# A graph network's attention stage: Silu values two chunks ahead, queries copied out first, softmax steps over five slots, messages one slot later

**Profile.** One profiled execution on the slowest core, in us unless ns is written; L12 is line 12 of the kernel. 1 busy time (PEld: TensorE's weight loads), 2 busy tenths in 40 slices (PEclk: granted clock), 3 DMA queues, 4 the chain that ended last, 5 costly groups with the idle time before them and its releaser, 6 DMA issues. The chain is left out here.

```text
span 3684.8 us, 62999 instructions
## 1 busy us (share of the span) xinstructions
PE 2798.7 (76%) x19436; PEld 2042.6 (55%) x19436; DVE 2145.7 (58%) x4031; ACT 1404.1 (38%) x2839; POOL 2199.7 (60%) x1928
## 2 busy tenths in 40 slices
PE   0004899999999999994249999999999999945680
PEld 0002555555555555553248787787788778742440
DVE  2113666666666666642616766777776776763417
ACT  1001444444444444442214544545554554530100
POOL 1052788878778888873047877877787787700000
PEclk9997999989899999997657988888898887887795
DMA  1211222222222222221041222212212121105160
GB/s 47 53 32 63 64 63 64 63 62 63 60 63 64 64 61 64 63 64 42 10 133 67 78 75 76 90 63 79 87 70 83 75 90 63 55 18 184 35 219 18
DMA packets 185461, 256.62 MB, mean 70 GB/s; under 512 B 93833, under 2 KB 148266, under 8 KB 184092
## 3 DMA queue, kind: packets, MB, share of 16 engines
q1 hardware_dynamic: 113292, 196.98, 16.0%
q0 software_dynamic: 71968, 57.04, 7.0%
HBM read 217.35 MB, written 35.66 MB: 69 GB/s over the span
## 5 line engine op out<-in xcount | busy, mean ns | idle before, releaser
L1973 POOL DMA_INDIRECT xa_got<-xa_table,xa_slot x825 | 1009.5, 1224 | 325.7 <-issue 204.6
L2427 POOL TENSOR_SCALAR from_src<-src_row,part 125x512 bf16<-125x512 bf16 (+1 forms) x325 | 487.0, 1499 | 311.3 <-DMA dst_row<-cell_rows 171.4
L2432 POOL TENSOR_SCALAR from_dst<-dst_row,half 128x512 bf16<-128x512 bf16 (+1 forms) x325 | 484.4, 1491 | 0.0
L2327 DVE TENSOR_TENSOR prod<-k_ps,q_cell 128x512 f32<-128x512 f32 (+1 forms) x325 | 214.1, 659 | 434.5 <-PE k_ps L2180 291.1
L2265 ACT ACTIVATE hid<-len_ps,L_gnn_be 128x512 f32<-128x512 f32 (+1 forms) x325 | 215.9, 664 | 615.3 <-PE len_ps L2162 615.0
L2220 PE MATMUL sum_bank<-msg,to_src_f 128*125 128x136 f32 x2450 | 430.4, 326 | 0.0
L2191 PE MATMUL bias_ps<-L_gnn_We_T,hid 128*128 128x8 f32 x2450 | 373.7, 278 | 0.0
L2220 PEld LDWEIGHTS sum_bank<-msg,to_src_f 128*125 128x125 f32 x2450 | 367.8, 220 | 0.0
L2191 PEld LDWEIGHTS bias_ps<-L_gnn_We_T,hid 128*128 128x128 f32 x2450 | 362.7, 226 | 4.7 <-issue 4.7
L1808 ACT ACTIVATE msg<-xa_got 125x384 f32<-125x384 f32 x275 | 143.7, 523 | 472.7 <-DVE xa_got L1902 470.9
L1896 DVE SCALAR_TENSOR_TENSOR efT<-ef_ps,L_gnn_be,gateT 128x375 f32<-128x375 f32 x275 | 166.2, 604 | 244.9 <-PE ef_ps L1711 244.8
(11 more groups left out here) (359 smaller groups left out, 4943.6 us busy)
## 6 DMA issues: line engine op xcount, KB each, us to landing
counts_in<-counts_dram SPq DMA_DIRECT2D x50, 784.0 KB, 4.6
ea<-in_edge_attr_dram SPq DMA_DIRECT2D x275, 93.8 KB
src_row<-cell_rows SPq DMA_DIRECT2D x25, 896.0 KB, 4.4
dst_row<-cell_rows SPq DMA_DIRECT2D x25, 896.0 KB, 6.2
counts_dram<-tally SPq DMA_DIRECT2D x25, 784.0 KB, 3.3
src_row<-cell_rows SPq DMA_DIRECT2D x25, 672.0 KB, 4.1
dst_row<-cell_rows SPq DMA_DIRECT2D x25, 672.0 KB, 5.5
xa_got<-xa_table,xa_slot POOLq DMA_INDIRECT x825, 3.3
```

Of the source, the lines that this page charges most:

```text
L1973: pool.indirect_dma_start(out=xa[:, k, :], out_offset=None, in_=g.xa[:, :], in_offset=bass.IndirectOffsetOnAxis(ap=xa_slot[:, k:k + 1], ax ...
L2427: pool.tensor_scalar(from_src[(b + c) % 2][:, 0:wide(c)], src_row[0:P, span(c)], t["part1"][0:P, 0:1], None, ALU.is_equal).then_inc(src_re ...
L2432: pool.tensor_scalar(from_dst[b][:, span(c)], dst_row[:, span(c)], t["half1"][:, 0:1], None, ALU.is_equal).then_inc(dst_ready, 1)
```

**Timings so far.**

| | us |
|---|---|
| median of 3 runs (3691.20 to 3708.05) | 3695.84 |
| the profiled execution's own time | 3686.56 |
| its span | 3684.80 |
| TensorE matmul busy in the span | 2798.7 (76%) |
| VectorE / ScalarE / GpSimd busy in the span | 2145.7 (58%) / 1404.1 (38%) / 2199.7 (60%) |
| a group's period in the cell stage: issues of the store at L2140, 2600.34, 2654.83 and 2709.31 | 54.49, 54.48 |
| 2040 to 3060, VectorE a chunk: means of L2345, L2346, L2327, L2356, L2335 | 0.672, 0.402, 0.658, 0.650, 0.645 |
| the same stretch, VectorE a group, softmax: means of L2365, L2371, L2376, L2381, L2385, L2387, L2391, L2392 | 0.623, 0.565, 0.550, 0.858, 0.269, 0.475, 0.167, 0.552 |
| the same stretch, GpSimd a chunk: means of L2427, L2432, L2441 | 1.502, 1.494, 0.296 |
| the same stretch: ScalarE's table loads before L2296 (Exp) and before L2265 (Silu), 19 each | 1.283 each |

**Task.**

```python
row, col = (edge_index[0], edge_index[1])
q = (x @ Wq.T + bq).reshape(n, H, HD)
k = (x @ Wk.T + bk).reshape(n, H, HD)
v = (x @ Wv.T + bv).reshape(n, H, HD)
attn = jnp.einsum('ehd,ehd->eh', q[row], k[col]) / math.sqrt(HD)
edge_bias = jax.nn.silu(edge_length @ We1.T + be1) @ We2.T + be2
attn = attn + edge_bias
cut = 0.5 * (jnp.cos(edge_length * math.pi / CUTOFF) + 1.0)
cut = cut * (edge_length < CUTOFF).astype(jnp.float32)
attn = attn * cut
attn_exp = jnp.exp(attn - jnp.max(attn, axis=0, keepdims=True))
attn_sum = jax.ops.segment_sum(attn_exp, row, num_segments=n)
attn = attn_exp / (attn_sum[row] + 1e-08)
out = jax.ops.segment_sum(attn[:, :, None] * v[col], row, num_segments=n)
```

**Change tried.** The stage's lag LATE goes from 4 to 5 slots. The matmul of the edge lengths and the Silu run two chunks ahead (before: one), with three `hid` buffers for two, and after the queries and keys of a slot, not ahead of them; ScalarE copies the queries out first and makes the Silu second. On VectorE `score_first` moves from the end of the last slot to slot 0 of the next group, `score_cut` and `score_gone` to slot 1, the maximum to slot 2, `peak_of_all` (split in two) to slot 3 and `below_peak` to slot 4, inside the slot's own work. The Exp stays in slot LATE - 1, now 4, and comes last in that slot. No operation is added or removed.

```diff
--- before.py
+++ after.py
@@ -2056,7 +2056,7 @@
 
     nc, NB, NW, t = g.nc, g.NB, g.NW, g.t
     NC = -(-NW // CELLS)
-    LATE = 4
+    LATE, AHEAD = 5, 2
     HALF = (NC + 1) // 2
     halves = [(0, HALF), (HALF, NC)]
     cells = lambda c: range(c * CELLS, min((c + 1) * CELLS, NW))
@@ -2072,7 +2072,7 @@
         len_row = sb("len_row", [9, NW * SLOTS], BF16)
         from_src = [sb(f"from_src{b}", [P, CELLS * SLOTS], BF16) for b in two]
         from_dst = [sb(f"from_dst{b}", [SLOTS, NW * SLOTS], BF16) for b in two]
-        hid = [sb(f"hid{b}", [C, CELLS * SLOTS]) for b in two]
+        hid = [sb(f"hid{b}", [C, CELLS * SLOTS]) for b in range(AHEAD + 1)]
         q_sb = [sb(f"q_cell{b}", [SLOTS, CELLS * C]) for b in two]
         prod = sb("prod", [SLOTS, CELLS * C])
         dots, score = sb("dots", [SLOTS, NW, H]), sb("score", [SLOTS, NW, H])
@@ -2106,6 +2106,10 @@
 
         def has(j):
             return not isinstance(j, int) or 0 <= j < NB
+
+        def ahead(j, c):
+            n = j * NC + c + AHEAD
+            return (n // NC, n % NC) if n < NB * NC else None
 
         def steps(j, b):
 
@@ -2188,7 +2192,7 @@
                     wait_count(pe, below_ready, j - 1)
                     pe.matmul(bias_ps[b][:, 0:NW * H], t["ones_b"][:], t["be2_3"][:], start=True, stop=False)
                 for i, v in enumerate(cells(c)):
-                    ins_ = pe.matmul(bias_ps[b][:, v * H:(v + 1) * H], hid[(b + c) % 2][:, i * SLOTS:(i + 1) * SLOTS],
+                    ins_ = pe.matmul(bias_ps[b][:, v * H:(v + 1) * H], hid[n % (AHEAD + 1)][:, i * SLOTS:(i + 1) * SLOTS],
                                      t["L1_gnn_We2_T"][:], start=False, stop=(v == NW - 1))
                 ins_.then_inc(biased, 1)
 
@@ -2233,15 +2237,14 @@
 
             def body(j, b, twos):
                 if isinstance(j, int) and j == 0:
-                    spread_len(0, 0)
+                    for c in range(AHEAD):
+                        spread_len(0, c)
                 for slot, c, late, later in steps(j, b):
                     if c is not None:
-                        if c + 1 < NC:
-                            spread_len(j, c + 1)
-                        elif has(j + 1):
-                            spread_len(j + 1, 0)
                         queries(j, b, c)
                         keys(j, b, c)
+                        if ahead(j, c):
+                            spread_len(*ahead(j, c))
                     if late:
                         tallies(*late)
                         values(*late)
@@ -2249,20 +2252,20 @@
                         bias(j, b, c)
                     if later:
                         sums(*later)
-                    if slot == 1 and has(j - 1):
+                    if slot == 2 and has(j - 1):
                         peaks_across(j - 1, 1 - b)
-                    if slot == 2 and has(j - 1):
+                    if slot == 3 and has(j - 1):
                         peaks_spread(j - 1, 1 - b)
 
             iterations(body)
 
         @block.scalar
         def _(act):
-            def hidden(j, b, c):
+            def hidden(j, c):
                 n = j * NC + c
                 act.wait_ge(len_ready, n + 1)
-                wait_count(act, biased, n - 1)
-                act.activation(hid[(b + c) % 2][:, 0:wide(c)], len_ps[:, 0:wide(c)], ACT.Silu, bias=t["L1_gnn_be1"][:, 0:1])\
+                wait_count(act, biased, n - AHEAD)
+                act.activation(hid[n % (AHEAD + 1)][:, 0:wide(c)], len_ps[:, 0:wide(c)], ACT.Silu, bias=t["L1_gnn_be1"][:, 0:1])\
                     .then_inc(hid_out, 1)
 
             def queries_out(j, b, c):
@@ -2297,23 +2300,22 @@
 
             def body(j, b, twos):
                 if isinstance(j, int) and j == 0:
-                    hidden(0, 0, 0)
+                    for c in range(AHEAD):
+                        hidden(0, c)
                 for slot, c, late, later in steps(j, b):
                     if slot == LATE + 1 and has(j - 2):
                         sums_done(j - 2)
                     if c is not None:
-                        if c + 1 < NC:
-                            hidden(j, b, c + 1)
-                        elif has(j + 1):
-                            hidden(j + 1, 1 - b, 0)
                         queries_out(j, b, c)
-                    if slot == LATE - 1 and has(j - 1):
-                        weights(j - 1, 1 - b)
+                        if ahead(j, c):
+                            hidden(*ahead(j, c))
                     if late:
                         d = late[2]
                         widen(*late)
                         if d % PAIR == PAIR - 1 or d == NC - 1:
                             tally_done(*late, twos if b and slot >= LATE else twos - 1)
+                    if slot == LATE - 1 and has(j - 1):
+                        weights(j - 1, 1 - b)
 
             iterations(body)
 
@@ -2383,6 +2385,8 @@
             def peak_of_all(j, b):
                 dve.wait_ge(peak_turned, j + 1)
                 dve.tensor_reduce(peak_col[:], peak_row_ps[b], AX, ALU.max).then_inc(peak_step, 1)
+
+            def peak_to_spread(j):
                 dve.wait_ge(peak_step, j * 2 + 1)
                 dve.tensor_scalar(peak_diag[:], t["ident"][0:H, 0:H], peak_col[:, 0:1], None, ALU.mult).then_inc(diag_ready, 1)
 
@@ -2394,26 +2398,28 @@
             def body(j, b, twos):
                 for slot, c, late, later in steps(j, b):
                     before = has(j - 1)
-                    if slot == 3 and before:
-                        below_peak(j - 1, 1 - b)
                     if late:
                         gatherers(*late)
-                    if slot == 0 and before:
+                    if slot == 1 and before:
                         score_cut(j - 1)
-                    if slot == 1 and before:
+                    if slot == 2 and before:
                         score_peak(j - 1)
                     if c is not None:
                         multiply(j, b, c)
+                    if slot == 3 and before:
+                        peak_of_all(j - 1, 1 - b)
+                    if slot == 4 and before:
+                        below_peak(j - 1, 1 - b)
                     if late:
                         weigh(*late)
                     if slot == 0 and before:
+                        score_first(j - 1, 1 - b)
+                    if slot == 1 and before:
                         score_gone(j - 1)
+                    if slot == 3 and before:
+                        peak_to_spread(j - 1)
                     if c is not None:
                         reduce(j, b, c)
-                    if slot == 2 and before:
-                        peak_of_all(j - 1, 1 - b)
-                    if c == NC - 1:
-                        score_first(j, b)
 
             iterations(body)
 
```

**After the run.** Faster: a run takes 4.7% less time than it did.

The changed kernel takes 3520.61 us (median of 4 runs, 3504.72 to 3534.30) for 3693.52 us before (4 runs beside it). The ratio is 0.9526, with a 95% interval of 0.9475 to 0.9577: 4.7% faster. The profiled execution took 3504.72 us, and its span is 3503.0 us for 3684.8.

A forecast was written before the change was run, and what follows sets the result against it. TensorE's clock was taken to bound part of each group, engine balance the rest. VectorE's 43.4 us floor plus some 2 to 3 us of gaps gave 46 us a group, saving about 205 us: 3490 us, range 3415 to 3645.

The forecast's parts named there:

- the clock bounds the stage: Where the change acts, TensorE's clock bounds part of each group: a slot takes 3.31 us at full clock, 6.19 at half.
- 8.6: Cost in us, per group before the change, of about three half-clock slots at 2.88 us extra each.
- the gap starts on ScalarE: The queries' copy stands behind a Silu with a 1.28 us table load, so VectorE's product waits 2.05 us.
- the clock no longer falls: TensorE's half-clock stretch, once in each group looked at, goes: 46 us a group for 54.5, 3490 us in all.
- 46 us a group at the full clock: Group time expected without clock falls, 8.5 us less in each of 24 groups, about 205 us.
- 43.4 us of VectorE's work: VectorE's floor for a group: 13 chunks of 3.03 us and 4.06 us of softmax.
- 2 to 3 us of gaps: Other gaps' cost over the floor per group; VectorE's extra steps leave TensorE gaps under 1 us in slots 0 to 3.
- the later messages help: The Exp's result is needed a slot later, one of the ways the gap leaves the path; no size of its own.
- The maximum over five slots: Each step of the softmax's maximum finds its input from TensorE made a slot before; no size of its own.
- The way to a slower kernel: Gaps over five slots cause a second half-clock stretch, 8.6 us in 25 groups: 3860 us; slower by over 0.5%: chance 0.06.

**Why the prediction was right, and where it was not.**

The main cause of the 173 us is one gap of TensorE in each group, which cost its own length and then pulled the clock down. Before, the queries' copy on ScalarE stood behind a Silu and its 1.28 us table load; VectorE's product waited 2.05 us for it, the one-hot matrices came late, and TensorE stood still for 1.76 us. Right after that the granted clock went from 1.00 to 0.50, the higher to the lower of its two levels, for about 17 us in 17 of 22 groups (10 us in four, 24 us in one). With the copy first the gap in that place is 0.45 to 0.56 us (in one group of the changed kernel 0.84 us). Three runs show that this is the cause. The kernel before with the Silu part alone (Silu two chunks ahead, the queries' copy ahead of it) gave the whole gain and more, 3465 us. The changed kernel without that part, with the spread softmax and the lag of 5 slots alone, had a gap of 1.4 to 2.0 us in that place and took 3631 us. And the kernel before, with six useless matmuls in the gap and nothing else changed, took 3536 us for 3692.

Point by point:

- That the clock bounds the stage was right. Its mean from 2040 to 2900 us was 0.85, so twice 0.15, or 0.30, of a 54.1 us period, 16.2 us, ran at the half level, and a slot there takes 6.19 us for 3.31. That makes 16.2 x (1 - 3.31/6.19) = 7.5 us a group, where the prediction had 8.6. After, the clock is 0.94 and the same sum gives 2.6 us. By this estimate about 5 of the 7.8 us that a group got shorter are the clock. The rest is largely the gaps themselves: TensorE's idle time fell from 3.6 to 1.9 us a group.
- That the gap starts on ScalarE, with the copy behind Silu's table load, was right: the order of the two alone brought the gap to 0.45 us and the kernel from 3698 to 3510 us. The Trainium skill (ScalarE: Activation LUTs, "What ACT_TABLE_LOAD costs") gives about 1283 ns for the load, and this trace agrees with 1.28 us. It adds a drain of about 1380 ns to every switch; here ScalarE's Silu started 0.01 us after the load's end and the load 0.02 us after the copy's end, so no such drain shows.
- That the clock no longer falls was wrong, and this is the step that failed. It fell in 15 of 22 groups, once in each and always about the tallies of slot 6, where TensorE has a gap of 0.55 us. Two more matmuls in that gap kept it at 1.00 throughout and brought the kernel from 3521 to 3449 us.
- The 46 us a group at the full clock was too high: such a group takes 43.96 us. It was built as 43.4 us of VectorE's work, taken as the floor, and 2 to 3 us of gaps. VectorE is not the floor: in that group it is busy 39.2 us, TensorE 42.1 us and GpSimd 41.9 us. The 43.4 us adds up durations that overlap (before, a message product of 0.69 us starts at 2660.90 and the next instruction already at 2661.51). What a group takes is TensorE's 42.1 us, which the prediction had about right, and 1.9 us in which it is idle, mostly waiting for VectorE's one-hot matrices. So 46 us was 2 us too high, and the falls it left out cost 2.4 us a group. The two errors nearly cancel: the mean came to 46.34 us, and the time to 3521 us where 3490 was forecast. The forecast's time was close in part by luck.
- That the later messages help, because the Exp's result is needed a slot later, was wrong. Beside the Silu part a lag of 5 slots for 4, with the Exp last in its slot, raised the time from 3465 to 3505 us, and a group at the full clock from 43.49 to 44.23 us. Slot 3 got a full chunk of late work where VectorE also finishes the maximum, and TensorE a wait of 0.57 us there. Which of the two, the lag or the Exp's place, costs how much stays open.
- The maximum over five slots did remove its wait (12.6 us to 0.3 us in 860 us where it was tried with the lag on the old Silu order), but beside the Silu part and the lag its effect on the time, 3505 to 3521 us, is within the uncertainty. It was not tried without the lag.
- The way to a slower kernel, more falls because the gaps are spread, was half seen: the gaps that were left did bring the clock down, but in one place of a group and not in two, and for 3 to 11 us each but for one stretch of 17 us. No group took longer than 52.3 us, where one took 54.1 us in the mean before.

**What to carry to other kernels.**

Where a trace shows the granted clock falling once a period, look for the idle time of TensorE just ahead of it and follow that back through the engines; here an in-order copy behind a table load two engines away set the clock of the matmuls. Putting the result that others wait for ahead of the slow one with slack is the larger part of the cure, and each part of a bundle should be timed alone, as one of these cost 30 to 40 us of what another gave. A cheap test of a suspected gap is to fill it with matmuls that nobody reads: if the kernel gets faster with more work, the clock was the price. And a sum of an engine's mean durations is no floor where its instructions overlap: VectorE's came to 43.4 us a group, and it was busy 39.2.

**What was not expected of the hardware.**

Gaps far shorter than the first one still bring the clock down: a gap of 0.55 us was enough in some groups, and the same gap, in the same slots, with the same loads, was not in others (periods of 47.06 and 43.96 us). Nor does a longer one always do it: in the kernel before TensorE waited 0.79 us for the softmax's maximum in every group and the clock never fell there, but with the long gap filled it fell right behind that very wait in several groups. The Trainium skill (TensorE: Matmul & The Clock Gate, "What's actually happening") states that the gate follows how busy TensorE has been recently, with two levels, and that its monitor runs free of the kernel. The two levels are those of this trace, 0.50 and 1.00, and the filled gap agrees with the first statement. Whether the free-running monitor is what tells the two groups apart, no run here shows.

The periods come in steps: 43.96, 45.6 to 45.8, 47.0, 48.8 and 52.3 us in the changed kernel, 43.66, 45.3, 46.8 and 48.5 us with the order alone. A fall costs roughly a multiple of 1.6 us, so that a schedule's time depends on how many such steps it takes. The Silu part whole and the order alone have gaps of 0.43 to 0.45 us ahead of their falls and still differ by 34 to 45 us (3465 and 3510 us), and why stays open.
